# A pair-product tower on eight cores: later gathers without waits for loads, later transposes further ahead, products of zeros in the tail

### What does this kernel compute?

```python
# e: 40 fields of 128 numbers for each row, gathered from 40 tables
e = jnp.stack([tbl_0[ids[:, 0]], ..., tbl_39[ids[:, 39]]], axis=1)    # (1024, 40, 128)
p, q = e[:, row, :], e[:, col, :]               # the 780 pairs i < j
z = jnp.einsum('bnd,end,bne->bn', p, L0_rec_kernel, q)   # kernel (128, 780, 128)
h = jnp.concatenate([z, dense_ctx], axis=1)     # (1024, 796)
h = jnp.maximum(h @ W_top1 + b_top1, 0.0)       # 512
h = jnp.maximum(h @ W_top2 + b_top2, 0.0)       # 256
y = h @ W_top3                                  # (1024, 1), all float32
```

### What does the change do?

From field 18 on (the 19th) a gather no longer waits for a load of the kernel. Groups of two fields are transposed 8 units ahead of their first use instead of 4, groups of four 14 ahead instead of 6. The first two, fields 20 and 21, thus come before unit 39 instead of 43; the next before 49, 61, 73, 80, 110 and 143 instead of 53, 65, 77, 88, 118 and 151. In the tail TensorE also multiplies zeros by zeros: 512 columns before the transpose of the last block, 128 before its products with W_top1, 256 after them. Nothing reads these results. VectorE sets the zeros at its start.

```diff
-GATHER_EVERY = 3
+GATHER_EVERY, GATHER_FREE = 3, 18
 MISC_BANK, H1_BANK, Y_BANK = 6, 7, 0
+
+IDLE_BANK = 3
...
-X_LEADS = {0: 1, 1: 3, 2: 4, 4: 6}
+X_LEADS = {0: 1, 1: 3, 2: 8, 4: 14}
...
+        zeros = sb("zeros", [PART, COLS])
...
+        zeros_ready = sem("zeros_ready")
...
-                if c is not None and (f == GATHERS_FIRST or c > gather_after(f - 1)):
+                if c is not None and f < GATHER_FREE and (f == GATHERS_FIRST or c > gather_after(f - 1)):
                     pool.wait_ge(k_loaded[c], 16)
...
+            nc.vector.memset(zeros[:, :], 0.0).then_inc(zeros_ready, 1)
...
+            def keep_busy(b, cols):
+
+                nc.tensor.matmul(bank_cols(b, 0, cols), zeros[:, 0:PART], zeros[:, 0:cols], start=True, stop=True)
+
...
+
+            pe.wait_ge(zeros_ready, 1)
+            keep_busy(MISC_BANK, COLS)
             fill_misc(len(MISC) - 1)
+
+            keep_busy(IDLE_BANK, PART)
             layer1(BLOCKS - 1)
+            keep_busy(IDLE_BANK, 2 * PART)
```

### Where does the old version spend its time?

One profiled execution on the slowest core, in us unless ns is written; L12 is line 12 of the kernel. 1 busy time (PEld: TensorE's weight loads), 2 busy tenths in 40 slices (PEclk: granted clock), 3 DMA queues, 4 the chain that ended last, 5 costly groups with the idle time before them and its releaser, 6 DMA issues.

```text
span 208.2 us, 3312 instructions; the slowest of 8 cores (202.0 to 208.2 us)
## 1 busy us (share of the span) xinstructions
PE 186.8 (90%) x606; PEld 102.6 (49%) x606; DVE 161.2 (77%) x776; ACT 141.9 (68%) x937; POOL 111.8 (54%) x133
## 2 busy tenths in 40 slices
PE   0159856999999999999999999999999999999976
PEld 0044413545345554555455555565645555555564
DVE  0008941699875999988999989998899998899951
ACT  2012360597884888977896979959888988788800
POOL 4773460073773888784857765297733696600000
PEclk9999995899999999999999999999999999999987
DMA  5899899999999999999999999999999999410000
GB/s 69 226 250 257 201 291 312 312 323 302 343 323 342 323 324 341 326 312 353 321 331 334 346 331 360 316 324 335 318 346 348 334 344 327 177 52 3 0 0 0
DMA packets 8065, 56.13 MB, mean 270 GB/s; under 512 B 1872, under 2 KB 2385, under 8 KB 5230
## 3 DMA queue, kind: packets, MB, share of 16 engines
q1 hardware_dynamic: 6766, 53.31, 78.4%
q0 software_dynamic: 1280, 2.62, 4.8%
HBM read 55.93 MB, written 0.00 MB: 269 GB/s over the span
## 4 chain that ended last, share of the span: by engine, by line
PE 79%; DMA 13%; issue 3%; ACT 3%; DVE 2%; SPq 0%; DVEq 0%
PE psum L504 60%; DMA k_raw<-kernels 8%; DMA x<-tbl,idx 5%; PE psum L502 4%; PE psum L501 4%; PE psum L500 4%; PE psum L475 3%; ACT psum L381 2%; PE psum L531 2%; PE psum L453 2%; DVE psum L407 1%; PE psum L460 1%; PE psum L467 1%; SPq L292 0%; PE psum L538 0%
## 5 line engine op out<-in xcount | busy, mean ns | idle before, releaser
L504 PE MATMUL psum<-k_raw,xT 128*128 128x512 f32 (+3 forms) x368 | 153.7, 557 | 0.0
L381 ACT ACTIVATE psum<-psum 128x128 f32<-128x128 f32 x452 | 118.4, 262 | 35.3 <-DVE psum L400 34.3
L407 DVE SCALAR_TENSOR_TENSOR psum<-psum,x 128x128 f32<-128x128 f32 x328 | 85.1, 325 | 35.0 <-PE psum L504 16.6
L504 PEld LDWEIGHTS psum<-k_raw,xT 128*128 128x128 f32 x368 | 66.9, 197 | 54.3 <-issue 45.5
L381 ACT ACTIVATION_READ_ACCUMULATOR psum<-psum 128x1 f32 x452 | 84.1, 186 | 0.0
L400 DVE TENSOR_TENSOR psum<-psum,x 128x512 f32<-128x512 f32 x113 | 79.7, 716 | 5.1 <-PE psum L504 4.1
L320 POOL DMA_INDIRECT x<-tbl,idx x40 | 38.5, 962 | 16.0 <-issue 7.8
L407 DVE DVE_READ_ACCUMULATOR psum<-psum,x 128x1 f32 x328 | 46.5, 142 | 0.0
L344 POOL TENSOR_TENSOR k_low<-k_raw,k_high 128x512 fp32r<-128x512 f32 x32 | 40.8, 1275 | 2.6
L342 POOL CAST k_high<-k_raw 128x512 fp32r<-128x512 f32 x32 | 19.6, 611 | 27.7 <-DMA k_raw<-kernels 27.4
L453 PE MATMUL psum<-ident,x 128*128 128x128 f32 x39 | 9.5, 304 | 17.5 <-DMA x<-tbl,idx 16.8
(11 more groups left out here) (21 smaller groups left out, 25.7 us busy)
## 6 DMA issues: line engine op xcount, KB each, us to landing
k_raw<-kernels SPq DMA_DIRECT2D x22, 2048.0 KB, 13.6
k_raw<-kernels SPq DMA_DIRECT2D x8, 512.0 KB, 6.0
w<-W SPq DMA_DIRECT2D x6, 256.0 KB, 13.8
k_raw<-kernels SPq DMA_DIRECT2D x3, 256.0 KB, 3.2
x<-tbl,idx POOLq DMA_INDIRECT x40, 8.3
w<-W SPq DMA_DIRECT2D x1, 512.0 KB, 13.0
w<-W SPq DMA_DIRECT2D x1, 56.0 KB
idx<-ids SPq DMA_DIRECT2D x1, 20.0 KB, 2.2
```

The costliest lines, as they stand in the source:

```text
L381: last = nc.scalar.activation(products, products, ACT.Copy, accum_out=h[:, DENSE + p:DENSE + p + 1])
L407: last = nc.vector.scalar_tensor_tensor(dots, dots, 1.0, x[:, i, :], ALU.mult, ALU.mult, accum_out=h[:, DENSE + p:DENSE + p + 1])
L504: last = nc.tensor.matmul(out, xT[:, field_slot(j), :], raw_cols(u, start, stop), start=True, stop=True)
```

### What were the times without the change?

| | before |
|---|---|
| time, median of 3 runs (lowest to highest) | 210.56 us (209.82 to 211.29) |
| the profiled execution | 210.21 us |
| its span on the slowest core, core 0 | 208.2 us |
| spans of the 8 cores | 202.0 to 208.2 us |
| busy TensorE, VectorE, ScalarE, GpSimd | 186.8, 161.2, 141.9, 111.8 us |
| mean granted clock of TensorE, core 0, core 4, the others | 0.975, 1.000, 0.992 |
| TensorE's idle time before transposes of fields, for gathers, core 0 | 16.8 us, 4 times, longest 9.8 us |
| share of the chain that ended last: TensorE, DMA | 79%, 13% |

### What did the forecast say?

TensorE, fully busy from 60 us, was taken to set the end: 210.56 + 3.7 (stall) + 1.8 (half clock) - 1.2 (tail) = 214.9 us. It predicted 214.8 us, 8 times in 10 between 212.3 and 216.8.

### What happened to the run time?

The edit cost 3.7% of the run time.

| | before | after |
|---|---|---|
| time, median of 4 runs | 210.19 us (209.34 to 211.29) | 218.43 us |
| ratio | | 1.0371, 95% interval 1.0294 to 1.0447 |
| profiled execution | 210.21 us | 218.69 us |
| spans of the 8 cores | 202.0 to 208.2 us | 210.3 to 216.6 us |
| the slowest core | core 0 | core 1 |

The four runs of after include a disturbed one of 244.27 us; the ratio here and those of the experiments leave such runs out, while the medians include them, and the other three are 217.30, 218.16 and 218.69 us.

A forecast was written before the change was run, and what follows sets the result against it.

The forecast's parts named there:

- the stall: Behind field 19's transpose, TensorE, free at 59.87, waits 3.7 us for field 21's gather, which lands at 63.6.
- nothing later takes it up: From 60 us to 180 us TensorE is busy 20.00 us in every 20, so an earlier stall is not made good.
- the dropped waits do nothing: On GpSimd, field 18's gather already stands behind unit 30's split, which waits for a later load: dropped waits buy nothing.
- the other groups find their fields landed: The groups moved ahead other than fields 20 and 21 find their fields landed; no stall forecast for them.
- half clock behind the stall: Behind field 21's wait, the clock probably falls to 0.50 for 3 to 4 us, costing 1.5 to 2 us.
- The tail: At the end, products of zeros may hold the clock: 1.2 us gained on cores where it fell, 0.4 lost on others.
- The sum: Whole kernel: 210.56 + 3.7 for the stall + 1.8 for half clock - 1.2 for the tail = 214.9 us.

### Why was the prediction right about the stall and wrong about its price?

The main cause of the slowdown is that fields 20 and 21 are transposed right behind field 19, before unit 39 instead of 43. That makes TensorE, which has no slack from there to the end, stand for 2.9 to 4.6 us, and then run at half clock for 3.4 to 10.2 us. Moving that one group in the kernel before gave 218.22 us (ratio 1.0330, where the whole change gave 1.0371); putting that one group back in the changed kernel gave 210.64 us (0.9984).

**That the stall comes, where, and how long: right.** The forecast was 3.7 us for want of field 21, issued at 55.28 us and 8.3 us under way. After, the two waits behind field 19's transpose sum to 3.57 us on the slowest core. It named only the gather; ScalarE had to drain the bank of field 19 too, which ended the first 2.09 us. This lies inside the wait for field 21 and adds nothing to it; on four of the eight cores the gather of field 20 ended that first wait instead, after 2.2 to 2.5 us. The Trainium skill (page "PSUM — Partial Sum Buffer", section "Engine vs sequencer instructions") says that TensorE's products start and complete in program order. The trace agrees: unit 39, which needs neither field, had begun 0.1 us behind field 19's transpose before, and after began only at 65.33 us, behind the two transposes.

**That nothing later takes it up: right.** The part from field 19's transpose to the sixth block's was 137.34 to 137.36 us on every core before, and 142.57 to 145.88 us after.

**That the dropped waits do nothing and the other groups find their fields landed: right.** With all transposes at their old places and all else of the change the time was 210.75 us (0.9963); with only fields 20 and 21 put back, and the later groups early, the part between those two transposes was 137.31 to 137.40 us on seven cores and 138.10 us on the eighth.

**What half clock behind the stall costs: wrong, and this made the number wrong.** The forecast put 1.8 us for it into its sum. On the slowest core it was 4.8 us: the clock was at 0.50 for some 10 us; summing one minus the clock over its stretches gives 0.84 for 64:66, 4.0 for 66:74 and 0.28 for 74:76, 5.1 us, of which about 4.8 us fell on work. With the waiting filled by products of zeros the clock did not fall there, and the time was 214.16 us, close to the forecast of 214.8 us for quite another sum.

Two things made the term too small. The first is how it was measured: it rests on 3 to 4 us at half clock behind early stalls of before, on core 0 on the stretch 33:36. But core 0 stayed at 0.50 until 38 us (36:38 shows 0.50 with 2.00 us of work), so that 4.8 us of work ran at half clock and lost 2.4 us. The second is that the slowest core sets the time. By core the loss was 1.5 to 4.8 us with a median of 2.5 us; two cores lost over 4.6 us, and one of them was the slowest.

Why the low clock lasts longer on one core than on another stays open. The idle times ahead of it do not tell: behind waits of 0.51, 0.94, 2.09 and 1.48 us (core 1) the clock was low for 10.2 us, behind 0.50, 1.06, 2.09 and 1.63 us (core 2) for 6.8 us, and behind 0.51, 0.97, 2.23 and 1.00 us (core 6 of the kernel that only moves fields 20 and 21) for 3.4 us.

The Trainium skill (page "TensorE: Matmul & The Clock Gate", section "What's actually happening") says that the array runs at 1.2 GHz by default and that activity releases it to 2.4 GHz. The traces agree on the two levels, and the products of zeros held the upper one; but full work did not bring it back at once, as core 1 was at 0.50 from 66 to 74 us with 2.00 us of work in each 2 us.

**The tail: nearly right.** Forecast was a gain of 1.2 us where the clock used to fall and a loss of 0.4 us where it did not. From the sixth block's transpose to TensorE's last product, cores that had fallen to 0.50 went from 8.80 to 9.27 us down to 7.95 us, a gain of 0.9 to 1.3 us; cores that had not, from 7.73 us to 7.95 us, a loss of 0.2 us.

**The sum.** Slowest core to slowest core the spans grew by 8.4 us, 208.2 to 216.6: 3.6 of waiting, 4.8 of half clock, 0.2 left over between the two transposes, 1.3 less in the tail, and 1.1 more before field 19's transpose (60.89 against 59.76 us). That last term stays open. The same part took 55.81 to 61.35 us in the kernel that only moves fields 20 and 21, and 57.40 to 61.62 us in the one with all transposes at their old places, which was not slower than before, so it varies by more than 1 us from core to core and run to run. Its mean over the cores is 57.7 us before and 58.6 us in the one that only moves the two fields, and 58.8 to 59.4 us in the four kernels with the dropped waits and the products of zeros; with one execution of each, a small cost of the dropped waits ahead of 60 us is neither shown nor excluded.

### What carries over to other kernels?

An engine that works strictly in order pays for an early prefetch step with everything behind it: before moving a step up, compare when its input lands and when its buffer is drained with when the engine gets there, group by group; here one group of seven was too early, and it alone cost 3.3%. A stall on TensorE is priced as its idle time plus half of the low-clock time behind it, and where the time is that of the slowest core, the longest such time can count, not the typical one. Read the low-clock time to its end, not from one stretch inside it. Where a wait can't be avoided, products nobody reads can hold the clock, in a gap they fit into.

### What was not expected of the hardware?

The clock stayed low with TensorE fully busy. On the slowest core it was 0.50 from 66 to 74 us at 2.00 us of work in each 2 us, and on one core of the kernel that only moves fields 20 and 21 from 62 us until past 74 us. The waits do not order the cores: in the changed kernel core 3 waited longest, 4.62 us, and was at 0.50 for 3.4 us; core 0 waited 3.58 us and was there for 6.8 us; core 1 waited 3.57 us and was there for 10.2 us. What tells these apart isn't shown.

The part from field 19's transpose to the sixth block's, 137 us with about 40 MB of loads on each core (293 GB/s on core 0) and eight cores at work, is the same to 0.02 us on the eight cores of before, where TensorE is never kept waiting in it. The spread between the cores is made ahead of it, 55.06 to 59.76 us, and in the tail, 7.73 to 9.27 us.
